# Edge counts summed on ScalarE and spread by one product a group, in a graph layer on one core

## The edit

ScalarE's relu also sums its row over the group's 512 edges (`accum_out`), which is the count of each window node, with the nodes across partitions. A small ScalarE copy behind SiLU takes it to `cnt_use`. TensorE makes one product of that column, repeated 128 times as the stationary side, with the identity, which writes the counts in every row as the four products with ones did. The load of `srcb` is issued one group earlier, ahead of that group's edge loads. The comparison is written in pieces of 25 blocks.

```diff
+SPAN = 25
...
+        cnt_win = sb("cnt_win", [P, NG])
+        cnt_use = sb("cnt_use", [P, NG])
...
                 if not (isinstance(i, int) and i == 1):
+                    take_waits(sp)
                     sp.wait_ge(pick_ready[q], i - 1)
...
                     if not first(i):
                         sp.wait_ge(pre_done, i * NG + (j - NG + 1))
+                    if not first(i) and j + 1 in PICKED:
+                        load_sources(i, j + 1)
                     base = load_base(sp, i, j)
...
-                    if not first(i) and j in PICKED:
-                        load_sources(i, j)
...
                 nc.scalar.activation(lhs[DE:P, j, :], lhs[DE:P, j, :], ACT.Relu, bias=1.0,
-                                     scale=-1.0).then_inc(ohT_ready, 1)
+                                     scale=-1.0, accum_out=cnt_win[DE:P, j:j + 1]).then_inc(ohT_ready, 1)
...
                 nc.scalar.activation(h[:, j, :, :], pre[j][:, :].rearrange("p (c f) -> p c f", f=D),
                                      ACT.Silu).then_inc(h_ready, 1)
+                act.wait_ge(ohT_ready, i * NG + (j + 1))
+                nc.scalar.activation(cnt_use[DE:P, j:j + 1].bitcast(F32R), cnt_win[DE:P, j:j + 1],
+                                     ACT.Copy).then_inc(cnt_kept, 1)
...
-                for c in range(GT):
-                    mm = nc.tensor.matmul(pagg[j % SUMS][:, WIN:2 * WIN], lhsT=ones[:, :].bitcast(F32R),
-                                          rhs=onehot[:, j, c, :].bitcast(F32R), start=(c == 0), stop=(c == GT - 1))
-                mm.then_inc(agg_done, 1)
+                pe.wait_ge(cnt_kept, i * NG + (j + 1))
+                nc.tensor.matmul(pagg[j % SUMS][:, WIN:2 * WIN],
+                                 lhsT=cnt_use[DE:P, j:j + 1].bitcast(F32R).to_broadcast([WIN, P]),
+                                 rhs=ident[DE:P, DE:P].bitcast(F32R), start=True, stop=True).then_inc(agg_done, 1)
...
-            nc.vector.tensor_scalar(ident[:, :], iota_f[:, :], node_f[:, 0:1], float(WIN), ALU.add,
+            nc.vector.tensor_scalar(ident[:, :].bitcast(F32R), iota_f[:, :], node_f[:, 0:1], float(WIN), ALU.add,
...
-                nc.vector.tensor_tensor(onehot[:, j, :, :].bitcast(F32R), i0, r0, ALU.is_equal).then_inc(oh_ready, 1)
+                nc.vector.tensor_tensor(onehot[:, j, :, :], i0, r0, ALU.is_equal).then_inc(oh_ready, 1)
...
-                nc.vector.tensor_tensor(pick[q][:, :, :], srcb[q][:, :].rearrange("p (a e) -> p a e", a=1)
-                                        .to_broadcast([P, NB, P]), node_ids[:, :, :],
-                                        ALU.is_equal).then_inc(pick_ready[q], 1)
+                for b0 in range(0, NB, SPAN):
+                    pk = nc.vector.tensor_tensor(pick[q][:, b0:b0 + SPAN, :],
+                                                 srcb[q][:, :].rearrange("p (a e) -> p a e", a=1)
+                                                 .to_broadcast([P, SPAN, P]), node_ids[:, b0:b0 + SPAN, :],
+                                                 ALU.is_equal)
+                pk.then_inc(pick_ready[q], 1)
```

More of the change, by code:

```diff
@@ L233, in gnn_kernel @@
         ohT_ready = sem("ohT_ready")
+        cnt_kept = sem("cnt_kept")
         oh_ready = sem("oh_ready")
```

## What the kernel has to compute

```python
h_src = node_features[src]
h_dst = node_features[dst]
msg_in = jnp.concatenate([h_src, h_dst, edge_features], axis=-1)
messages = jax.nn.silu(msg_in @ W1 + b1) @ W2 + b2
aggregated = jax.ops.segment_sum(messages, dst, num_segments=num_nodes)
count = jax.ops.segment_sum(jnp.ones((dst.shape[0],), messages.dtype), dst, num_segments=num_nodes)
aggregated = aggregated / jnp.clip(count, 1.0)[:, None]
gate_in = jnp.concatenate([node_features, aggregated], axis=-1)
gate = jax.nn.sigmoid(gate_in @ Wg + bg)
transform = jnp.tanh(gate_in @ Wt + bt)
updated = gate * node_features + (1.0 - gate) * transform
# then two layer norms
```

## Where the time went without the edit

| | |
|---|---|
| median of 3 timed executions | 561.36 us (559.63 to 562.73) |
| the profiled execution's own time | 560.59 us |
| its span | 558.5 us |
| TensorE matmul busy | 528.7 us (95%) |
| VectorE busy | 378.6 us (68%) |
| ScalarE busy | 254.6 us (46%) |
| GpSimd busy | 401.2 us (72%) |
| ScalarE's small index copy (L550), 96 of them | 202 ns each |

### Profiler output for the unedited kernel

The page is one execution under the profiler, slowest core; times in us unless marked ns, Lnnn a source line. Parts: engine busy times, 40 slices in busy tenths (PEclk is TensorE's granted clock), DMA queues, the critical chain, the costliest instruction groups (busy, mean ns, idle before and its releaser), DMA issues.

```text
span 558.5 us, 19100 instructions
## 1 busy us (share of the span) xinstructions
PE 528.7 (95%) x6204; PEld 504.7 (90%) x6204; DVE 378.6 (68%) x1038; ACT 254.6 (46%) x494; POOL 401.2 (72%) x372
## 2 busy tenths in 40 slices
PE   5869999999999999999999999999999999999971
PEld 5769999999999999999999999999999999999950
DVE  7754445767676776767677676767767676776656
ACT  3523645345545534554554455455445545544410
POOL 6684777878777777777777777777777777777400
PEclk9979999999999999999999999999999999999975
DMA  7945444345443544444354544435354444534100
GB/s 216 305 130 136 125 113 135 106 123 131 116 128 107 132 110 130 126 114 129 106 132 110 131 125 114 130 106 134 106 132 124 114 131 104 133 109 131 54 6 12
DMA packets 64585, 67.79 MB, mean 121 GB/s; under 512 B 20096, under 2 KB 44625, under 8 KB 64561
## 3 DMA queue, kind: packets, MB, share of 16 engines
q1 hardware_dynamic: 47453, 40.04, 25.1%
q0 software_dynamic: 11712, 24.01, 18.0%
q10 hardware_dynamic: 5396, 3.42, 2.3%
HBM read 62.53 MB, written 4.89 MB: 121 GB/s over the span
## 4 chain that ended last, share of the span: by engine, by line
PE 89%; DMA 4%; DVE 3%; SPq 2%; issue 1%; ACT 0%; DVEq 0%
PE pre L705 38%; PE pre L695 18%; PE pagg L744 16%; PE pagg L747 8%; PE pna L685 3%; PE pna L684 3%; PE pnx L671 2%; DMA xT_all<-in_xT 2%; PE pna L682 1%; PE pre L641 1%; DMA src_d<-src 1%; SPq L352 1%; DMA srcb<-src_d 1%; SPq L362 1%; DMA win<-pdst_d 0%
## 5 line engine op out<-in xcount | busy, mean ns | idle before, releaser
L449 POOL DMA_INDIRECT gath<-psrc_d,idx x350 | 384.2, 1098 | 115.1 <-issue 98.4
L705 PE MATMUL pre<-parts,pick 128*128 128x128 bf16 x3750 | 217.5, 219 | 0.2 <-DVE pick L1009 0.2
L705 PEld LDWEIGHTS pre<-parts,pick 128*128 128x128 bf16 x3750 | 213.6, 98 | 0.9 <-issue 0.4
L559 ACT ACTIVATE h<-pre 128x512 f32<-128x512 f32 x104 | 61.6, 593 | 184.7 <-DVE pre L1002 164.1
L695 PE MATMUL pre<-win,lhs 128*128 128x128 f32 x800 | 114.2, 286 | 0.3 <-issue 0.3
L744 PE MATMUL pagg<-onehot,h 128*128 128x64 f32 x832 | 107.0, 272 | 0.0
L744 PEld LDWEIGHTS pagg<-onehot,h 128*128 128x128 f32 x832 | 103.8, 193 | 2.3 <-issue 1.1
L695 PEld LDWEIGHTS pre<-win,lhs 128*128 128x128 f32 x800 | 97.3, 192 | 8.0 <-issue 8.0
L1009 DVE TENSOR_TENSOR pick<-srcb,node_ids 128x3200 bf16<-128x3200 uint16 x50 | 91.0, 1820 | 16.5 <-DMA srcb<-src_d 16.2
L1019 DVE TENSOR_TENSOR aggcnt<-aggcnt,pagg 128x128 f32 x104 | 29.7, 286 | 72.5 <-PE pagg L747 72.0
L541 ACT ACTIVATE lhs<-dstb,base_col 64x512 f32<-64x512 int32 x104 | 74.5, 717 | 6.8 <-DMA lhs<-in_efT 4.4
(11 more groups left out here) (123 smaller groups left out, 334.5 us busy)
## 6 DMA issues: line engine op xcount, KB each, us to landing
dstb<-in_dst_flat SPq DMA_DIRECT2D x100, 128.0 KB
lhs<-in_efT SPq DMA_DIRECT2D x100, 128.0 KB
gath<-psrc_d,idx POOLq DMA_INDIRECT x350
win<-pdst_d SPq DMA_DIRECT2D x104, 32.0 KB
srcb<-src_d SPq DMA_DIRECT2D x50, 32.0 KB
xT_blk<-in_xT SPq DMA_DIRECT2D x25, 64.0 KB, 2.0
x_all<-in_x SPq DMA_DIRECT2D x25, 64.0 KB, 1.9
xT_all<-in_xT SPq DMA_DIRECT2D x6, 256.0 KB, 8.3
```

The costliest lines, as they stand in the source:

```text
L449: nc.gpsimd.indirect_dma_start(out=gath[:, j, c, :], out_offset=None, in_=psrc_d, in_offset=bass.IndirectOffsetOnAxis(ap=idx[:, j, c:c + 1 ...
L559: nc.scalar.activation(h[:, j, :, :], pre[j][:, :].rearrange("p (c f) -> p c f", f=D), ACT.Silu).then_inc(h_ready, 1)
L705: mm = nc.tensor.matmul(pre[j][:, PC * D:(PC + 1) * D], lhsT=pick[q][:, b, :], rhs=parts[:, k, b, :], start=False, stop=(b == NB - 1 and k ...
```

## Forecast, written ahead of the run

TensorE sets the pace until the gathers' lead is spent; then gathers hold the iteration near 18.5 us instead of 19.52. About 1.0 us x 25 = 25 us saved gives 536 us, between 528 and 551 us.

## Measured

The edit saved 2.7% of the run time.

The changed kernel takes 545.74 us (545.34 to 546.54), the kernel before 561.16 us beside it: the ratio is 0.9727, with a 95% interval of 0.9697 to 0.9756, so it is faster by 15.4 us. The profiled execution has a span of 543.8 us.

The account below looks back on a forecast made before the run.

Parts of the forecast that it names:

- The step that failed: TensorE's count products: one of four stays per group at 0.107 us, relieving TensorE of 33 us, or 1.29 us an iteration.
- the 18.2 us forecast: What TensorE alone would need for an iteration after the change, against 19.52 us before.
- hold the iteration at 18.5 us: Gathers need at least 18.4 us; once their 5 us lead is spent, VectorE's addition waits and the iteration settles near 18.5.
- the delay of the gathers at a comparison: GpSimd's gathers during VectorE's two comparisons an iteration: at least about 0.45 us lost at each.
- the prediction's own rule: A gather starting during VectorE's comparison finishes only 0.82 us after it; one took 1.97 instead of 0.94 us.
- 17.5 us for 14 gathers: GpSimd's gathers in an iteration, with only 0.30 us between them: 14 x 1.25 us, before delays at comparisons.
- loading the source numbers one group earlier would bring nothing: The earlier source load was said to remove no wait in the steady loop; no gain was counted.
- The strongest way to the other side: Comparisons fall badly against gathers, iteration stays 19.5 us, count-copy waits add 0.05 us a group: 566 us; slower given 0.03.
- priced rightly as harmless: ScalarE, busy 46%, gains a sum and a copy of about 0.2 us a group, ready before TensorE needs it.

## Review

### Why the range held and the sum was still wrong

**The main cause of the 15.4 us.** TensorE is the engine that sets the pace before and after the change, and its iteration fell by 0.44 us, from 19.52 to 19.08 us; over the loop that is 11.0 us. The rest is mostly an earlier start of the loop (3.0 us). The gain in an iteration is a third of what removing three count products of four suggests, because the new product uses 64 rows of the array between products that use 128, and TensorE pays 0.11 us more at it and 0.12 us more at the products behind it. With the kernel before altered only so that one count product of each group used 64 rows, it took 580.64 us in place of 560.34.

**The step that failed: the new product would cost as much as an old one, 0.107 us, so TensorE would be relieved of 1.29 us an iteration.** Removing the three products was worth what was said: the counts took 0.42 us a group on the chain. The new one took 0.22 us, not 0.107, and the edge products behind it 1.09 in place of 0.97 us in three groups of four. With the product widened to 128 rows it took 0.09 us, the edge products 0.97, and the iteration fell to 18.18 us, close to the 18.2 us forecast. The trace of before had a sign of it: edge products behind the node products, which use 1 and 33 rows, took 1.09 us there and 0.97 us elsewhere.

**That GpSimd's gathers of source rows would then hold the iteration at 18.5 us: not reached in the changed kernel, and mis-sized where it is.** At 19.08 us an iteration VectorE's addition never waited for a gather. With the 128-row product the gathers did take over, after some five fast iterations (until 163 us), at 20.0 us, not 18.5, and the kernel took 555.07 us; with four gathers of fourteen also left out it took 523.07 us. The term that was off is the delay of the gathers at a comparison (VectorE's making of `pick`, two an iteration), taken at its least, 0.45 us. By the prediction's own rule, that a gather which starts during a comparison ends 0.82 us after it, the delay lies between 0.45 and 1.70 us, depending on when the gather starts. The timeline of the kernel with the 128-row product (start, length, operation, idle before) shows what it is once the gathers limit:

```profile
282.31 1.82 DVE L1019 TENSOR_TENSOR pick<-srcb,node_ids 128x3200 bf16<-128x3200 uint16 x1
...
292.49 1.82 DVE L1019 TENSOR_TENSOR pick<-srcb,node_ids 128x3200 bf16<-128x3200 uint16 x1
```

```profile
282.51 2.43 POOL L454 DMA_INDIRECT gath<-psrc_d,idx  x1 [0.30 <-issue]
285.25 0.94 POOL L454 DMA_INDIRECT gath<-psrc_d,idx  x1 [0.30 <-issue]
...
292.74 2.39 POOL L454 DMA_INDIRECT gath<-psrc_d,idx  x1 [0.30 <-issue]
295.43 0.94 POOL L454 DMA_INDIRECT gath<-psrc_d,idx  x1 [0.30 <-issue]
```

A gather that starts 0.2 us into the 1.82 us comparison loses 1.49 us (2.43 - 0.94). Over five comparisons in a row the losses were 1.16, 0.53, 1.49, 1.45 and 1.13 us, a mean of 1.15; twice that and 17.5 us for 14 gathers make 19.8 us. Over all comparisons from 100 to 480 us the mean, with what a gather already running loses counted in, was 1.18 us with the 128-row product, 0.99 in the kernel before and 0.79 in the changed kernel. In the changed kernel the comparisons fell more kindly:

```profile
274.91 1.82 DVE L1018 TENSOR_TENSOR pick<-srcb,node_ids 128x3200 bf16<-128x3200 uint16 x1
...
275.92 1.63 POOL L454 DMA_INDIRECT gath<-psrc_d,idx  x1 [0.31 <-issue]
...
277.85 0.94 POOL L454 DMA_INDIRECT gath<-psrc_d,idx  x1 [0.30 <-issue]
```

There this gather lost 0.69 us, and the one before it 0.25 us. From 172 to 502 us of the changed kernel the time from the end of a group's last gather to its addition stayed the same within 0.2 us for each of the four groups (7.7 to 10.1 us). With the 128-row product it shrank, for the same group, from 8.3 us at 73 us to 1.7 us at 187 us. So the gathers' pace is not a constant of their own: it hangs on when the comparisons come. That in the changed kernel the comparisons, and through them the gathers, follow TensorE's iteration is what these figures suggest; no run tested it by itself.

**That loading the source numbers one group earlier would bring nothing: wrong by about 3 us.** It was judged by the steady loop, where TensorE waited 0.2 us in all for a comparison. But with the load put back alone the kernel took 549.16 us: at the start of the loop the second comparison waited 4.25 us for its data, the picked products ran 1.8 us later from there on, and VectorE's addition came to wait for the gathers (0.5 us in all between 250 and 300 us, 6.8 us between 450 and 500). The loop's 3.0 us earlier start is another matter: with the load put back the first picked products began earlier still (46.31 us, against 46.85), and TensorE's first products of the groups at 34.57 us (35.35 in the changed kernel, 36.67 before). So the load doesn't explain those 3.0 us, and no run shows what does.

**The strongest way to the other side**, 566 us, was that the comparisons fall badly against the gathers, with small waits for the count's copy besides. It did not happen in the changed kernel, but the first half of it is just what the 128-row product met. **ScalarE** was priced rightly as harmless: its busy share rose from 46% to 51%, and TensorE waited for none of it in the loop.

**That the range held was luck.** With a count product as cheap as forecast the kernel takes 523 us if four gathers of fourteen are left out and 555 us with all of them, which is outside the range of 528 to 551 us. The dearer 64-row product kept TensorE slow enough that the gathers, whose delay was taken too small, never held the kernel up, and put it in between, at 545.74 us.

### What to carry to other kernels

Before counting a small product as cheap, look at what stands around it in the chain of waits: here a product on half of the rows among products on all rows cost more than twice as much as forecast and slowed the products behind it too. When two engines both run without gaps, one of them may be following the other's rhythm; relieving the first doesn't give its whole gain, and can cost if it moves the second's collisions. Look at a step off the path where the loop starts, too, and not only by the wait it removes in the steady loop.

### What the runs showed of the hardware

- A 64-row product between products on 128 rows of the array cost TensorE 0.11 us at itself and 0.12 us at the products behind it, at a granted clock of 1.00. The 64-row product took 0.22 us, the 128-row one with the same columns 0.09.
- A sum within a ScalarE operation shows as an operation of its own behind it, here of 0.18 us. In the changed kernel:

```profile
269.59 0.63 ACT L549 ACTIVATE lhs<-lhs 64x512 f32<-64x512 f32 x1
...
270.13 0.18 ACT L549 ACTIVATION_READ_ACCUMULATOR lhs<-lhs 64x1 f32 x1
```

- A gather that starts during VectorE's 1.82 us comparison ended 0.80 to 0.83 us after the comparison did, every time in the kernel before and in the changed one; with the 128-row product, for one, at 284.94 us (282.51 + 2.43) behind a comparison that ended at 284.13 (282.31 + 1.82). The Trainium skill ("GPSIMD Engine Reference", Specifications) says that GpSimd shares its SBUF interfaces with VectorE and that VectorE instructions with two inputs in SBUF contend; the comparison is one, and the rows agree.
- In one stretch of the kernel with the 128-row product the granted clock fell behind waits of TensorE. It waited 1.03 us before 248.11 us and 0.45 us before 249.72; from 250.5 to 257 us the mean granted clock was 0.74 (1.00 in the 6.5 us ahead and the 5 us behind), so part of the stretch ran at 1.2 in place of 2.4 GHz, and the 75 picked products took 5.95 us there where they take 4.35 in the timeline at the full clock. No run tested by itself that the waits lowered it.
